# A transformer block on eight cores: an earlier transposition of the maxima at each turn, key sums two scores later, and idle products in a wait

### What does this kernel compute?

```python
ssg = silu(c) @ ada_w + ada_b            # shifts, scales, gates
h = modulate(layernorm(x, ln1_w, ln1_b), msa_shift, msa_scale)
q, k, v = split(h @ qkv_w + qkv_b, 3)    # 16 heads of 32
attn = softmax(einsum('bhqd,bhkd->bhqk', q, k) / sqrt(32))
a = einsum('bhqk,bhkd->bhqd', attn, v) @ proj_w + proj_b
x = x + msa_gate * a
h = modulate(layernorm(x, ln2_w, ln2_b), mlp_shift, mlp_scale)
x = x + mlp_gate * (gelu(h @ fc1_w + fc1_b) @ fc2_w + fc2_b)
```

### Which lines change?

At a turn, key tile 14 of groups 0 to 2, the order on TensorE was: scores 0, 1, 2; values; key sums; transposition of the maxima; score 3; two maxima products (none in the last turn). It is now: scores 0, 1, 2, 3; transposition; values; maxima; and the key sums stand behind the first two scores of key tile 15. In the last group, which has no turn, the order is kept. Before the early fc1, when the work that TensorE can do is done and it waits for two tiles of `h2`, 18 products of a 128x128 tile with 256 columns are written to a bank that the next product starts anew; their results aren't used.

```diff
+FILLERS = 18
@@
+            def step_sums(s, kt):
+
+                for p in range(PAIRS):
+                    if s < LAST and SUMS_AT[p] == kt:
+                        key_sums(s, p, p % 2 == 1)
+                    if s >= 1 and SUMS_AT[p] == NKT + kt:
+                        key_sums(s - 1, p, p % 2 == 1)
+                    if s == LAST and p in LAST_PAIRS and LAST_PAIR_AT[p] == kt:
+                        key_sums(s, p, False)
@@ def narrow(s, kt)
-                for p in range(PAIRS):
...
+                if kt != TURN_AT:
+                    step_sums(s, kt)
@@ for s in range(NG), for kt in range(NKT)
+                    behind_turn = s + 1 < NG and kt == TURN_AT + 1
@@
                         score(s, kt, j)
+                        if turning and j == HG - 1:
+                            turn_max(s + 1)
+                            narrow(s, kt)
+                        if behind_turn and j == 1:
+                            step_sums(s, TURN_AT)
                         if behind:
                             for m in part_j:
                                 maximum(*m)
-                        if s < LAST and j == 2 and kt % 2 == 0:
+                        if s < LAST and j == 2 and kt % 2 == 0 and not turning:
                             narrow(s, kt)
                         if s == LAST and j == 0 and kt % 2 == 1:
                             narrow(s, kt - 1)
-                        if turning and j == 2:
-                            turn_max(s + 1)
+                            if kt - 1 == TURN_AT:
+                                step_sums(s, kt - 1)
@@ def early_fc1(f)
                     pe.wait_ge(norm_done, LAST + TT)
+                    for n in range(FILLERS):
+                        nc.tensor.matmul(f_bank(f)[:, 0:CH // 2], w1_hi[0][:, 0, 0:P], w1_hi[0][:, 0, 0:CH // 2], start=True, stop=True)
                     pe.wait_ge(h2_done, 2)
```

### Where does the old version spend its time?

How to read it: one execution, slowest core, us unless ns; L and a number is a source line. 1 busy time by engine, 2 the same in 40 slices (tenths; PEclk the granted TensorE clock), 3 DMA queues, 4 the chain that set the end, 5 groups by cost and what they waited for, 6 DMA issues and landing times.

```text
span 485.8 us, 6767 instructions; the slowest of 8 cores (482.9 to 485.8 us)
## 1 busy us (share of the span) xinstructions
PE 473.6 (97%) x2534; PEld 307.7 (63%) x2534; DVE 310.6 (64%) x533; ACT 216.6 (45%) x386; POOL 160.0 (33%) x140
## 2 busy tenths in 40 slices
PE   8999999999999999999999999999999979999997
PEld 8777887787687545544544444543443779888885
DVE  5665568688667978657666867746940775735453
ACT  2535323223211656547555556656785284414210
POOL 1100000000000487667667577668771100000000
PEclk9899999999999999999999999998999989999999
DMA  7946989943143933232062300008001890000002
GB/s 221 321 157 196 286 282 258 277 149 113 27 156 79 196 67 66 65 73 61 2 151 67 65 2 17 8 1 279 27 1 60 232 317 22 0 1 0 0 2 86
DMA packets 26744, 53.31 MB, mean 110 GB/s; under 512 B 3336, under 2 KB 3400, under 8 KB 26712
## 3 DMA queue, kind: packets, MB, share of 16 engines
q1 hardware_dynamic: 26712, 52.88, 38.1%
HBM read 40.93 MB, written 11.03 MB: 107 GB/s over the span
## 4 chain that ended last, share of the span: by engine, by line
PE 91%; DVE 4%; ACT 3%; issue 1%; DMA 0%; POOL 0%; ACTq 0%; POOLq 0%
PE bank L632 19%; PE bank L743 12%; PE bank L590 12%; PE bank L734 11%; PE bank L873 9%; PE bank L887 9%; PE bank L753 5%; DVE mpart L1144 3%; PE bank L673 2%; PE bank L798 2%; PE bank L573 2%; PE bank L554 2%; PE bank L763 2%; ACT prob L1014 2%; PE bank L693 1%
## 5 line engine op out<-in xcount | busy, mean ns | idle before, releaser
L1144 DVE TENSOR_REDUCE mpart<-bank 128x1 f32<-128x512 f32 x256 | 160.6, 683 | 63.7 <-PE bank L590 63.3
L359 POOL TENSOR_TENSOR pair<-prob 128x512 f32<-128x512 f32 x112 | 146.9, 1341 | 101.3 <-ACT prob L1014 101.2
L1014 ACT ACTIVATE prob<-bank 128x512 f32<-128x512 f32 x256 | 132.6, 613 | 78.5 <-PE bank L734 78.1
L590 PE MATMUL bank<-ks,qs 96*128 96x512 f32 x256 | 107.9, 428 | 1.8 <-DVE mpart L1144 0.9
L734 PE MATMUL bank<-qs,ks 97*128 97x512 f32 x256 | 92.4, 408 | 1.6 <-ACT prob L1014 1.1
L590 PEld LDWEIGHTS bank<-ks,qs 96*128 96x128 f32 x256 | 47.7, 188 | 48.5 <-issue 21.9
L743 PE MATMUL bank<-prob,vs 128*32 128x512 f32 x512 | 63.8, 611 | 0.0
L734 PEld LDWEIGHTS bank<-qs,ks 97*128 97x128 f32 x256 | 47.6, 189 | 23.2 <-ACT prob L1014 12.6
L534 POOL TENSOR_TENSOR rstd<-var_eps,minus_half 128x1 f32<-128x1 f32 x20 | 12.3, 615 | 130.1 <-DVE var_eps L1093 130.1
L990 ACT ACTIVATE st<-bank,qkv_b 128x512 fp32r<-128x512 f32 x20 | 13.6, 688 | 44.8 <-PE bank L632 42.8
L743 PEld LDWEIGHTS bank<-prob,vs 128*32 128x32 f32 x512 | 13.9, 110 | 29.9 <-issue 16.3
(11 more groups left out here) (140 smaller groups left out, 612.8 us busy)
## 6 DMA issues: line engine op xcount, KB each, us to landing
ks<-k_dram SPq DMA_DIRECT2D x45, 256.0 KB, 5.2
w_raw<-in_fc_w SPq DMA_DIRECT2D x8, 1024.0 KB, 13.0
k_dram<-st SPq DMA_DIRECT2D x15, 512.0 KB, 3.4
ada<-in_ada_w SPq DMA_DIRECT2D x6, 1024.0 KB, 10.3
x_in<-in_x SPq DMA_DIRECT2D x8, 512.0 KB, 9.7
qs<-q_dram SPq DMA_DIRECT2D x12, 256.0 KB, 7.0
q_dram<-st SPq DMA_DIRECT2D x4, 512.0 KB, 4.7
wk_raw<-in_qkv_w SPq DMA_DIRECT2D x2, 512.0 KB, 11.1
```

Of the source, the lines that this page charges most:

```text
L359: engine.tensor_tensor(pair[pair_slot(s, p)][:, j, :], prob[2 * p % RING][:, j, :], prob[(2 * p + 1) % RING][:, j, :], ALU.add).then_inc(p ...
L590: nc.tensor.matmul(mx_ps[n % NBANK][:, :], qs[s % 3][0:STACK, j, q * P:(q + 1) * P], ks[s % 2][0:STACK, j, c * CH:(c + 1) * CH], start=Tru ...
L1014: nc.scalar.activation(prob[kt % RING][:, j, :], score_bank(HG * n + j)[:, :], ACT.Exp, scale=SCALE).then_inc(exp_done, 1)
L1144: nc.vector.tensor_reduce(mpart[:, jq, c:c + 1], mx_ps[n % NBANK][:, :], AX_X, ALU.max).then_inc(mx_free, 1)
```

### How fast was the old version?

| what | value |
|---|---|
| time, median of 3 runs | 486.71 us |
| the profiled execution: time; span of its slowest core, 5 | 487.6 us; 485.8 us |
| span of the cores 0 to 7 | 482.9, 484.9, 483.8, 483.6, 485.0, 485.8, 485.3, 484.9 us |
| mean granted clock of these cores | 0.999, 0.992, 0.992, 0.996, 0.993, 0.989, 0.993, 0.992 |
| busy share PE, DVE, ACT, POOL | 97%, 64%, 45%, 33% |
| PE waits, whole span, core 5: for DVE h_lo; for ACT prob; for DVE mpart; for DMA qs<-mrow | 2.6; 1.1; 0.9; 0.3 us |
| granted clock 325 to 335 us, cores 5 and 6; the others | 0.83; 1.00 |
| granted clock of core 5, 394 to 396, 396 to 398, 398 to 400 us | 0.53, 0.62, 1.00 |
| granted clock 393 to 400 us, cores 0 to 7 | 1.00, 0.81, 0.94, 1.00, 0.77, 0.76, 0.76, 0.82 |

### Did it help?

New time over old: 0.9959, so close to no change.

| | before | after |
|---|---|---|
| median of 13 runs | 487.43 us | 485.49 us |
| ratio, with its 95% interval | | 0.9959 (0.9948 to 0.997) |
| profiled execution: time; span of the slowest core | 487.6; 485.8 us (core 5) | 485.44; 483.6 us (cores 1 and 3) |
| span of core 5 | 485.8 us | 482.4 us |
| span of core 3 | 483.6 us | 483.6 us |

The kernel is 1.94 us faster, by 0.41%; 3.4 us were forecast. Every core whose clock did not fall in the attention takes 209.1 to 209.2 us there in both orders ("first to last score": from the start of the first score product to the start of the last).

The account below looks back on a forecast made before the run. TensorE, busy 97% of the span, was taken as the bound, leaving only waits, poor pacing and a low clock. Turns 2.1 us plus second normalisation 1.3 us made 3.4 us: 483.3 us, 8 times in 10 within 481.8 to 485.6.

Parts of the forecast that it names:

- The 18 idle products fit, and the fall of the clock goes: Second normalisation: 18 fillers take 2.2 us within TensorE's 2.63 us wait for h_lo; the clock fall costing about 1.3 us goes.
- The turns bring 2.1 us: Three turns: 0.9 us won in the last and 0.6 us in each of the first two, together about 2.1 us.
- net loss of 0.25 us for the new order: Last turn: 0.25 us lost with score 4 at the exponentials' pace; first two turns: the + 0.24 - 0.49 beside 0.86.
- a wait of 0.3 us for the row of maxima: Last turn: about 0.3 us of wait for the row of maxima goes, part of the 0.9 us won there.
- the 0.86 us of the sums are hidden: Turns: key sums, moved later, fall where the scores wait for exponentials anyway, so their 0.86 us is hidden.
- 0.6 us were forecast: First two turns: the VectorE maxima that set the pace start earlier by 0.86 + 0.24 - 0.49 = 0.6 us each.
- The clock may hold behind the last turn: Values behind the last turn, cores 5 and 6: denser work may keep the clock up, 1.6 us there, 0.8 us for the kernel.
- The strongest way to slower: Clock falls before the fillers: 4.3 us in a 2.6 us wait, delayed sums cancel the turns' gain; 488.5 us; no separate chance.

### Why was the prediction wrong on the turns and right on the idle products?

**The main cause.** The kernel gains because TensorE's clock stays up, not because work is hidden. Most of it, 1.2 to 1.6 us of 1.94 us, is the clock behind the second normalisation, which the idle products keep at 1.00: the kernel took 487.43 us before and 485.87 us with the idle products alone; with the new order alone it took 486.63 and 486.71 us, with both 485.49 us. The other 0.4 to 0.8 us come with the new order, and they too are a clock that falls less often, behind the last turn. The work of the attention itself is no shorter: from the start of the first score product to the start of the last, a core whose clock holds takes 209.0 to 209.3 us in all four kernels.

**"The 18 idle products fit, and the fall of the clock goes": right.** They took 2.40 us where 2.2 us were forecast, inside a wait of 2.63 us, and the clock stayed at 1.00 on all eight cores where it had fallen on six. Forecast 1.3 us; leaving them out cost 1.2 us, adding them to the kernel before gave 1.6 us. As forecast, the wait itself stayed, and the useful products started hardly earlier: 3.59 us after the start of the transpositions that stand ahead of the wait (387.15 to 390.74 us), 3.68 us before (388.98 to 392.66 us).

**"The turns bring 2.1 us": wrong, they bring no time of their own.** The forecast took the key sums of a turn, 0.86 us, as hidden behind the turn, in all three turns. Against that it set a net loss of 0.25 us for the new order, and in the last turn it counted a wait of 0.3 us for the row of maxima as gone. The table has what the turns took, from the first score of key tile 13 to the first score of key tile 3 of the next group, as means over the cores whose clock holds; these cores lie within 0.04 us of each other.

| kernel | first and second turn, each | last turn |
|---|---|---|
| before | 22.67 us | 14.64 us |
| after | 22.72 us | 14.56 us |
| after, key sums put back right behind the values | 23.01 us | 14.73 us |
| after, key sums of the turn on 32 of 512 columns | 22.16 us | 13.89 us |
| before, key sums of the turn on 32 of 512 columns | 21.86 us | 13.84 us |

- The step that failed is "the 0.86 us of the sums are hidden". The cut to 32 columns takes 0.80 us off the block (TensorE is held 0.20 us in place of 1.00 us). In the old place the kernel feels all of it, 0.80 us a turn. In the new place, where it should have felt nothing, it feels 0.56 us in the first two turns and 0.67 us in the last. So moving the sums hid 0.24 us and 0.13 us of them.
- Why they don't hide: TensorE's short waits behind a turn come from having filled its buffers, and that stock is what feeds VectorE and ScalarE meanwhile. In the first turn, when the block began at 211.24 us, VectorE had work up to 212.31 us, 1.07 us. The block took 1.00 us, and another 0.54 us passed until the next product could be reduced: 1.54 us against 1.07 us, and VectorE stood idle 0.47 us. ScalarE stood idle 0.57 us in the last turn. With the sums cut, both idle times were gone.
- In the first two turns the maxima did begin earlier, by 0.51 us where 0.6 us were forecast; the idle time of 0.47 us then took that back.
- The net loss for the new order was too small in the first two turns. With the score and the transposition ahead and the sums put back right behind the values, these turns took 0.35 us longer than before, where 0.25 us were forecast. In the last turn it was 0.09 us; the forecast, 0.25 us lost and 0.3 us of wait won, had it come out even.
- The wait of 0.3 us for the row of maxima did go. No gain of its own is seen for it: behind it ScalarE's exponentials set the pace, and the whole last turn became 0.08 us shorter.

The displaced sums give back 0.29 us in each of the first two turns and 0.17 us in the last, and the new order costs 0.35, 0.35 and 0.09 us. The two cancel, and the attention stays as long as it was.

**"The clock may hold behind the last turn": right in kind and size (1.6 us forecast, 1.7 and 1.8 us measured).** Cores 5 and 6 went from 210.9 and 210.8 to 209.2 and 209.1 us. The forecast tied this fall to these two cores; in other executions of the kernel before, it is other cores whose mean clock is as low. Count core executions, one core in one execution; a mean clock of 0.996 is one fall, 0.992 or 0.993 two, 0.989 three, with a fall in the first slices among them. In none of the changed kernel (88), nor in any of the kernel with the sums put back (80), was the mean clock below 0.995, while the old order with idle products had 7 of 88 at 0.992 or 0.993, and the kernel before 7 of 104 at 0.989, with spans of 485.7 to 487.4 us. That the order keeps this clock up is shown by these counts. Through what it does so stays open: the forecast's reason was denser work, and TensorE's waits in the last turn did fall from about 0.5 us to 0.22 us, and to 0.30 us with the sums put back, but no run varies them alone.

**The other cores set the end.** Core 5 gained 3.4 us, from 485.8 to 482.4 us, as much as the sum had, but by luck: 1.8 us of it came from the clock behind the last turn and the rest from the clock in the normalisation, none from the order of the work itself. Core 3, whose clock had fallen at neither place, stayed at 483.6 us and is now among the slowest. The forecast had the turns lift all cores; they lift none. And it named the clock behind the last turn, with 0.8 us for the kernel, but left it out of its sum. So the sum of 3.4 us had 2.1 us that didn't come and lacked 0.4 to 0.8 us that did; that 1.94 us came all the same owes something to luck.

**The strongest way to slower did not happen.** The idle products ran at full clock, 2.40 us for 18, not 4.3 us.

### What carries over to other kernels?

A wait of the busiest engine is free room only as far as the stock behind it reaches: before moving a block there, compare the block's length with the work that the engine which sets the pace still has in its buffers, less the time to the first new result. Price each reorder on both sides, what goes behind and what comes ahead. And when a few idle products keep a clock up, count the gain on the slowest core of each execution, not on the core that suffers most.

### What did the runs show of the hardware?

- Products into 32 output partitions run side by side on TensorE when their neighbours write to other partitions. Up to the start of the next full product, eight passes for four heads hold TensorE 1.00 us, and two passes for one head 0.97 us. Spreading the four heads over four scores at the three turns made the attention 8.0 us longer (217.2 against 209.2 us) and the kernel 493.38 us. The Trainium skill, page TensorEngine Tiling (Array Packing), section Tiling Modes, says that different tiles of the array can work in parallel; the trace agrees, by these two numbers.
- A change between such products and full ones costs about 0.1 us on each side: a score followed by them stands 0.33 us ahead, where scores and maxima follow each other at 0.24 us, and the next full product comes 0.52 us behind the start of the last pass, where the two rounds of four passes are 0.43 us apart. The same section of the Trainium skill says that changing the tiling mode drains the engine; the trace fits that. The key sums in a block of their own so hold up the stream 1.00 us, where two rounds of 0.43 us would be 0.86 us.
- From the start of the first product behind the sums to the start of its reduction on VectorE pass 0.54 us (212.24 to 212.78 us). That time comes on top of the sums once VectorE has used up the products that stood ready for it.
- One more fall of the clock to half costs a core here about 1.4 us: over the executions of the kernel before, cores at a mean clock of 0.996, 0.992 and 0.989 have median spans of 483.4, 484.8 and 486.2 us. In the attention, where TensorE has hardly a wait, it was 1.7 and 1.8 us on the two cores that had it.
